# Chunked scan of a Mamba-2 layer: one exponential from PSUM, fused state decay, 64-column pairs, new call order

### Which function is being tuned?

```python
# graph layer (per core x: 2048 x 128; adj: 2048 x 2048)
A = relu((adj + adj.T) * 0.5); d = sum(A, 1) ** -0.5
x = x + relu((I - d[:, None] * A * d[None, :]) @ (layernorm(x) @ W))
# Mamba-2 layer on layernorm(x); L = 2048, chunks of 128, 4 heads of 64, state of 64
z, xBC, dt = split(layernorm(x) @ W_in)
xh, B, C = split(silu(causal_conv4(xBC)))
dt = softplus(dt + dt_bias); cum = cumsum(dt * -exp(A_log))      # within a chunk, falling
Lmat = exp(cum[l] - cum[s]) where l >= s, else 0
Y = (C B^T * Lmat) @ (xh * dt)  +  (C * exp(cum)) @ state_before  + D * xh
state = state_before * exp(cum[-1]) + B^T @ (exp(cum[-1] - cum) * xh * dt)
x = x + rmsnorm(Y * silu(z)) @ W_out @ W_lin + b_lin
```

### What was edited?

`Lx` is now one Exp per head straight from PSUM with the bias `ncum` (the cumulative sum negated); what lies on the wrong side of the mask gets 1e30 from a bf16 identity matmul ahead of the four differences, so that its exponential is 0. `decayed_g` takes min(Lx, 1) times C·B from PSUM; the Relu pass and the masking of C·B are gone. The decay of the state is part of the DVE instruction that adds the chunk's part, and GpSimd has none. `xdtb` and `state` are stored without zero halves; a chunk end is five pairs of matmuls, each of a pair writing its own 64 PSUM partitions. `chunk_in` transposes all 128 rows of B and C, and multiplies with a zero-padded copy of C (`CG`), which one more DMA for each group fills. The calls of every engine, those of the graph stage too, stand in a new order.

```diff
 def decay_l(h, c):
+    t_.matmul(p_diff[:, :], identb[:, :], over(below[:, :], 1, H), start=True, stop=False, skip_group_check=True)
     for hh in range(H):
         ins = t_.matmul(p_diff[:, hh * P:(hh + 1) * P], over(minus[:, c * H + hh, 0], 1, P), cumT[:, h, :],
-                        start=True, stop=True)
+                        start=False, stop=True, skip_group_check=True)
-def fall_l(h, c):
-    for hh in range(H):
-        ins = a_.activation(Lx[:, cb, hh, :], p_diff[:, hh * P:(hh + 1) * P], ACT.Relu, bias=cum_s[...])
 def exp_l(h, c):
-    a_.activation(Lx[:, cb, :, :], Lx[:, cb, :, :], ACT.Exp, scale=-1.0).then_inc(l_exp, 1)
+    for hh in range(H):
+        ins = a_.activation(Lx[:, cb, hh, :], p_diff[:, hh * P:(hh + 1) * P], ACT.Exp, scale=-1.0,
+                            bias=ncum[:, h, c * H + hh:c * H + hh + 1])
-def masked_g(h, c):
-    v_.tensor_tensor(Gx[:, cb, :], p_tg[cb][:, 320:448], upper[:, :], ALU.mult).then_inc(gx_done, 1)
 def decayed_g(h, c):
-    v_.tensor_tensor(Mx[:, cb, :, :], over(Gx[:, cb, :], 1, H), Lx[:, cb, :, :], ALU.mult)
+    v_.scalar_tensor_tensor(Mx[:, cb, :, :], Lx[:, cb, :, :], 1.0, over(p_tg[cb][:, 384:512], 1, H),
+                            ALU.min, ALU.mult)
-def decayed_state(h, c):                      # GpSimd
-    g_.tensor_tensor(state[:, 1 - cb, :, :], state[:, cb, :, :], over(Ex[:, cb, :, P - 1], 2, P), ALU.mult)
 def next_state(h, c):                         # VectorE
-    for hh in range(2):
-        rows = slice(hh * DS, (hh + 1) * DS)
-        own = state[rows, 1 - cb, :, hh * HD:(hh + 1) * HD]
-        ins = v_.tensor_tensor(own, own, p_y[rows, 2 * P:3 * P].rearrange("p (j d) -> p j d", j=2), ALU.add)
+    for j in range(2):
+        ins = v_.scalar_tensor_tensor(state[:, 1 - cb, j, :], state[:, cb, j, :], Ex[:, cb, j, P - 1:P],
+                                      p_y[:, 2 * P + j * HD:2 * P + (j + 1) * HD], ALU.mult, ALU.add)
 def chunk_in(h, c):
-    t_.transpose(tg[:, DI:DI + DS], xs[0:DS, 2, cs], ident[0:DS, 0:DS])
-    t_.matmul(tg[:, 320:448], xs[0:DS, 2, cs], CC[0:DS, cs], start=True, stop=True)
+    t_.transpose(tg[:, DI:DI + P], xs[:, 2, cs], ident[:, :])
+    t_.matmul(tg[:, 384:512], xs[:, 2, cs], CG[:, h % 2, c * P:(c + 1) * P], start=True, stop=True)
 def chunk_out(h, c):
     for j in range(2):
-        t_.matmul(y, xp[:, 4 * j * HD:4 * j * HD + P], Mx[:, cb, 2 * j, :], start=True, stop=False)
-        t_.matmul(y, xp[:, (4 * j + 1) * HD:(4 * j + 1) * HD + P], Mx[:, cb, 2 * j + 1, :], ...)
-        t_.matmul(y, state[:, cb, j, :], CE[:, cb, j, :], start=False, stop=True)
+        for hh in range(2):
+            half_y = p_y[hh * HD:(hh + 1) * HD, j * P:(j + 1) * P]
+            t_.matmul(half_y, xdtb[:, cb, 2 * j + hh, :], Mx[:, cb, 2 * j + hh, :], start=(j == 0), stop=False)
     for hh in range(2):
-        ins = t_.matmul(p_y[:, 2 * P:3 * P], Bp[:, cb, (1 - hh) * DS:(1 - hh) * DS + P], xdd[:, cb, hh, :, :]...)
+        t_.matmul(p_y[hh * HD:(hh + 1) * HD, 2 * P:3 * P], xdtb[:, cb, H, :], xdd[:, cb, hh, :, :]...)
+    pe.wait_ge(ce_done, n + 1)
+    for j in range(2):
+        for hh in range(2):
+            rows = slice(hh * HD, (hh + 1) * HD)
+            ins = t_.matmul(p_y[rows, j * P:(j + 1) * P], state[rows, cb, j, :], CE[rows, cb, j, :], ...)
```

More of the change, by code:

```diff
@@ L169, in gnn_mamba @@
         CE = room[:, at0 + 2 * H * P:at0 + 2 * H * P + 4 * P].rearrange("p (a j l) -> p a j l", a=2, j=2)
+        CG = sb("CG", [P, 2, GT])
         Mx = sb("Mx", [P, 2, H, P])
-        Gx = sb("Gx", [P, 2, P])
+        below = sb("below", [P, P], BF16)
         Ex = sb("Ex", [P, 2, 2, P])
         xdd = sb("xdd", [P, 2, 2, 2, HD])
[L174 to L177, removed]
+        xdtb = sb("xdtb", [P, 2, H + 1, HD])
+        state = sb("state", [P, 2, 2, HD])
         w_late = sb("w_late", [P, sum(LATE.values())])
@@ L257, in gnn_mamba @@
         silu_done = [sem(f"silu_done{i}") for i in range(5)]
[L258 removed]
+        cc_in, cg_in = [sem(f"cc_in{hh}") for hh in range(2)], sem("cg_in")
         g_mm, diff_mm, e_mm, mid_mm = sem("g_mm"), sem("diff_mm"), sem("e_mm"), sem("mid_mm")
[L260 removed]
+        e_exp, l_exp = sem("e_exp"), sem("l_exp")
         ce_done, xdd_done = sem("ce_done"), sem("xdd_done")
         xdt_done, m_done, yst_done = sem("xdt_done"), sem("m_done"), sem("yst_done")
[L263 removed]
+        state_done = sem("state_done")
         gate_done, late_gate_done, sq_done = ([sem(f"{n}{j}") for j in range(2)] for n in ("gate_done", "late_gate_done", "sq_done"))
@@ L345, in _ @@
                 pool.wait_ge(zeroed, 3 + part)
+            g_.tensor_copy(identb[:, :], ident[:, :]).then_inc(consts_pool, 1)
             g_.memset(dA[:, :], 0.0)
-            g_.memset(state[:, :, :, :], 0.0)
-            g_.memset(dtv[:, :, :, :], 1.0)
-            g_.tensor_copy(identb[:, :], ident[:, :]).then_inc(consts_pool, 1)
+            g_.memset(cumT[:, :, :], 0.0)
+            g_.memset(CG[:, :, :], 0.0)
+            g_.memset(state[:, 0, :, :], 0.0)
+            g_.memset(dtv[:, :, :, :], 1.0).then_inc(consts_pool, 1)
             def scales(j):
@@ L587, in cum_t @@
                 act.wait_ge(parts_mm, f + 1)
-                a_.activation(cumT[:, f, :], p_cumT, ACT.Copy).then_inc(cumT_done, 1)
+                a_.activation(cumT[0:48, f, :], p_cumT, ACT.Copy).then_inc(cumT_done, 1)
             def tap3(p, i):
@@ L647, in _ @@
             relu(5)
-            mirrored(0)
             relu(6)
             mirrored(1)
+            table(ACT.Exp, 3)
             relu(7)
             mirrored(2)
+            table(ACT.Exp, 1)
             relu(8)
@@ L723, in _ @@
             normed_t(1)
+            table(ACT.Silu, 0)
+            exp_e(0, 0)
+            exp_dt(1)
+            tap3(1, 0)
             graph_product(2)
+            exp_l(0, 1)
+            tap3(1, 2)
             exp_e(0, 1)
[L726 to L729, removed]
+            cum_t(1)
             exp_e(0, 2)
[L731 to L734, removed]
             exp_l(0, 2)
-            exp_e(0, 3)
@@ L737, in _ @@
[L737 to L746, removed]
+            tap3(1, 1)
+            exp_l(0, 3)
+            table(ACT.Silu, 2)
+            silu_z(1, 1)
+            silu_x(1, 0)
+            norm2(2)
+            silu_z(1, 0)
+            normed_t(2)
+            exp_l(1, 0)
+            exp_e(0, 3)
@@ L747, in _ @@
+            table(ACT.Exp, 7)
+            exp_dt(2)
+            silu_x(1, 2)
             silu_x(1, 1)
-            silu_x(1, 2)
-            table(ACT.Exp, 5)
-            exp_dt(2)
             tap3(2, 0)
-            exp_l(1, 0)
-            exp_e(1, 0)
-            fall_l(1, 1)
             graph_product(3)
             exp_l(1, 1)
+            exp_e(1, 0)
+            cum_t(2)
+            tap3(2, 2)
+            square(0, 1)
+            exp_e(1, 1)
             square(0, 0)
-            table(ACT.Exp, 1)
@@ L759, in _ @@
-            cum_t(2)
+            exp_l(1, 2)
             tap3(2, 1)
[L761 to L766, removed]
+            exp_l(1, 3)
             exp_e(1, 2)
-            exp_l(1, 3)
+            norm2(3)
             exp_e(1, 3)
+            silu_x(2, 0)
             silu_z(2, 0)
-            norm2(3)
-            table(ACT.Silu, 2)
+            normed_t(3)
+            silu_z(2, 1)
@@ L773, in _ @@
+            silu_x(2, 2)
             silu_x(2, 1)
[L774 to L779, removed]
+            exp_dt(3)
+            exp_e(2, 0)
             exp_l(2, 0)
+            exp_l(2, 1)
+            tap3(3, 0)
             square(1, 1)
-            exp_e(2, 0)
-            fall_l(2, 1)
-            exp_dt(3)
+            exp_l(2, 2)
+            exp_e(2, 1)
             square(1, 0)
-            tap3(3, 0)
@@ L787, in _ @@
-            fall_l(2, 2)
-            exp_e(2, 1)
-            table(ACT.Exp, 3)
-            exp_l(2, 1)
-            exp_l(2, 2)
             tap3(3, 2)
-            fall_l(2, 3)
+            tap3(3, 1)
             exp_l(2, 3)
+            table(ACT.Exp, 5)
+            cum_t(3)
             exp_e(2, 2)
-            tap3(3, 1)
+            exp_l(3, 0)
             exp_e(2, 3)
-            silu_z(3, 1)
+            silu_x(3, 0)
             silu_z(3, 0)
-            silu_x(3, 0)
-            cum_t(3)
@@ L805, in _ @@
             exp_e(3, 0)
-            fall_l(3, 1)
-            exp_l(3, 0)
-            table(ACT.Exp, 7)
+            exp_l(3, 1)
             square(2, 1)
-            exp_l(3, 1)
             square(2, 0)
+            exp_l(3, 2)
             exp_e(3, 1)
-            fall_l(3, 2)
-            exp_l(3, 2)
             exp_e(3, 2)
-            fall_l(3, 3)
             exp_l(3, 3)
             exp_e(3, 3)
+            silu_z(3, 1)
             square(3, 0)
@@ L822, in _ @@
             square(4, 0)
+            table(ACT.Silu, 4)
+            square(5, 0)
             square(5, 1)
-            square(5, 0)
+            table(ACT.Silu, 6)
         @block.vector
@@ L1068, in result @@
```

(272 more changed lines are left out.)

380 lines of the change are left out of this document (153 added, 227 removed).

### What does the profiler show before the change?

One profiled execution on the slowest core, in us unless ns is written; L12 is line 12 of the kernel. 1 busy time (PEld: TensorE's weight loads), 2 busy tenths in 40 slices (PEclk: granted clock), 3 DMA queues, 4 the chain that ended last, 5 costly groups with the idle time before them and its releaser, 6 DMA issues.

```text
span 206.3 us, 3306 instructions; the slowest of 8 cores (197.6 to 206.3 us)
## 1 busy us (share of the span) xinstructions
PE 173.1 (84%) x920; PEld 115.2 (56%) x920; DVE 143.9 (70%) x447; ACT 126.5 (61%) x326; POOL 94.8 (46%) x128
## 2 busy tenths in 40 slices
PE   0000987599999999989999999979999999999983
PEld 0000434446555554345467676739788766878882
DVE  0308638664586883338866899896889899995782
ACT  2204344467856981246896979845499979396610
POOL 8404305022325582240521282385476949458962
PEclk9999999889999999999997999995999999999999
DMA  5999999999997300000020001000002100210011
GB/s 105 299 163 350 335 318 293 316 323 319 295 324 250 108 3 2 0 0 0 0 54 0 2 0 44 12 0 0 0 3 51 51 5 2 51 53 1 2 53 53
DMA packets 11154, 21.86 MB, mean 106 GB/s; under 512 B 1152, under 2 KB 4352, under 8 KB 11136
## 3 DMA queue, kind: packets, MB, share of 16 engines
q1 hardware_dynamic: 11136, 21.65, 35.5%
HBM read 19.55 MB, written 1.05 MB: 100 GB/s over the span
## 4 chain that ended last, share of the span: by engine, by line
PE 45%; DVE 18%; DMA 16%; issue 10%; ACT 5%; POOL 4%; SPq 1%; POOLq 0%; DVEq 0%
DMA work<-in_adj_t 16%; PE bank L1403 16%; PE bank L1394 5%; PE bank L1472 4%; DVE graph L992 3%; PE bank L1529 2%; PE bank L1530 2%; PE bank L1535 2%; PE bank L1565 2%; PE bank L1532 2%; PE bank L1425 2%; DVE Mx L1022 2%; DVE state L1033 2%; DVE graph L1042 2%; PE bank L1514 2%
## 5 line engine op out<-in xcount | busy, mean ns | idle before, releaser
L1403 PE MATMUL bank<-graph,xd 128*128 128x512 f32 x128 | 64.3, 628 | 3.1 <-DVE xd L871 3.0
L1403 PEld LDWEIGHTS bank<-graph,xd 128*128 128x128 f32 x128 | 23.6, 203 | 25.0 <-issue 23.5
L537 ACT ACTIVATE graph<-graph 128x512 f32<-128x512 f32 (+7 forms) x26 | 19.8, 761 | 28.7 <-DVE graph L844 28.7
L1394 PE MATMUL bank<-ident,graph 128*128 128x128 f32 x120 | 17.5, 284 | 21.7 <-ACT graph L537 21.7
L355 POOL TENSOR_TENSOR rsd<-deg,half 128x1 f32<-128x1 f32 x16 | 12.4, 774 | 48.1 <-DVE deg L857 48.0
L1394 PEld LDWEIGHTS bank<-ident,graph 128*128 128x128 f32 x120 | 14.5, 144 | 31.2 <-ACT graph L537 17.3
L844 DVE TENSOR_TENSOR graph<-graph,work 128x512 f32<-128x512 f32 (+7 forms) x26 | 22.3, 865 | 11.4 <-DMA work<-in_adj_t 11.4
L992 DVE SCALAR_TENSOR_TENSOR graph<-graph,w_late 128x512 f32<-128x512 f32 x36 | 28.5, 815 | 0.9 <-ACT graph L597 0.8
L1472 PE MATMUL bank<-xnT,w_late 128*128 128x512 f32 x40 | 22.3, 648 | 0.7 <-ACT graph L597 0.6
L544 ACT ACTIVATE graph<-bank 128x512 f32<-128x512 f32 (+3 forms) x36 | 18.6, 520 | 5.8 <-PE bank L1394 5.8
L413 POOL TENSOR_TENSOR state<-state,Ex 128x256 f32<-128x256 f32 x15 | 10.7, 714 | 20.9 <-ACT Ex L615 9.5
(11 more groups left out here) (114 smaller groups left out, 357.4 us busy)
## 6 DMA issues: line engine op xcount, KB each, us to landing
graph<-in_adj SPq DMA_DIRECT2D x5, 448.0 KB, 11.6
work<-in_adj_t SPq DMA_DIRECT2D x5, 448.0 KB, 12.0
graph<-in_adj SPq DMA_DIRECT2D x5, 384.0 KB, 13.7
work<-in_adj_t SPq DMA_DIRECT2D x5, 384.0 KB, 14.2
graph<-in_adj SPq DMA_DIRECT2D x5, 320.0 KB, 12.0
work<-in_adj_t SPq DMA_DIRECT2D x5, 320.0 KB, 10.6
graph<-in_adj SPq DMA_DIRECT2D x6, 256.0 KB, 6.0
work<-in_adj_t SPq DMA_DIRECT2D x6, 256.0 KB, 6.7
```

The costliest lines, as they stand in the source:

```text
L537: a_.activation(cols, cols, ACT.Relu, accum_out=rsp[:, j, slot:slot + 1]).then_inc(relu_done, 1)
L1394: ins = t_.transpose(p_mir[m % 4][:, (i - i0) * P:(i - i0 + 1) * P], S_[:, i, k * P:(k + 1) * P], ident[:, :])
L1403: ins = t_.matmul(p_lap[q][:, :], xd[:, k, :], S_[:, k, q * LT:(q + 1) * LT], start=(k == 0), stop=(k == KT - 1))
```

### How long did it take before?

| what | value |
|---|---|
| time, median of 3 (lowest, highest) | 205.69 us (204.79, 206.29) |
| the profiled execution's own time | 207.8 us |
| its span on the slowest core (all cores) | 206.3 us (197.6 to 206.3) |
| busy: PE, DVE, ACT, POOL | 173.1, 143.9, 126.5, 94.8 us |
| chain that ended last: PE, DVE, DMA, issue, ACT, POOL | 45, 18, 16, 10, 5, 4% |

### Faster or slower?

The kernel now needs 5.9% less time.

The changed kernel takes 193.75 us (median of 4 runs, 193.07 to 194.49) against 205.99 us of the kernel before (median of 4, 204.79 to 206.44): a ratio of 0.941, 95% interval 0.937 to 0.944. That is 12.2 us less, where 5 us less was forecast. In the profiled executions the spans of the cores are 188.5 to 192.8 us, where they were 197.6 to 206.3 us.

What follows compares the result with a forecast made beforehand. TensorE and VectorE were taken to bound the chunk stage together, ScalarE close behind. From 205.7 us, less 3 (VectorE), 2 (TensorE) and 1 (ScalarE chain), plus 1 (table switches), came 200.7 us, range 194 to 206.5 us.

Steps and rivals of the forecast that it cites:

- The product "keeps 512 elements": VectorE's multiply in each chunk: it keeps 512 elements, so its time was taken as equal, no gain or loss.
- The state update, taken as equal too: VectorE's state update in each chunk: it stays two small instructions, so its time was taken as equal.
- Two thirds of the 4.5 us of masking on VectorE, 3 us: Masking of C·B, 0.284 us in 16 chunks, leaves VectorE; about two thirds lie where VectorE sets the pace: 3 us gained.
- GpSimd's decay of the state, said not to set the end for long, 0 us: GpSimd loses the decay of the state, 10.7 us; it does not set the end for long, so no gain counted.
- 1 us for the shorter chain through ScalarE: The 0.643 us exponential over SBUF no longer stands between a chunk's differences and product: 1 us gained.
- TensorE, 2 us of a net 5.5: TensorE in 16 chunks: pairs gain 11 us, mask costs 3.7, transpose 1.8; of net 5.5 us, 2 count, as engines alternate.
- Overlap: Chunk end on TensorE: five overlapping pairs take 1.1 us against 1.8; without overlap, ten calls take 2.2, kernel about 208 us.
- 0.1 us a chunk for the wider transpose, 1.8 us: TensorE's wider transpose in each chunk: adds about 0.1 us, 1.8 us in all.
- More switches of ScalarE's tables take back 1 us: ScalarE: more table switches between Exp and Silu cost 1 us.
- "The new order may cost or give something", 0 us: The new call order of the engines: may cost or give something; no time entered in the sum.

### Why was the prediction wrong?

The direction was right, the size was not: 200.7 us was forecast (194 to 206.5), 193.75 us was measured, a gain of 12.2 us where 5 us was forecast.

**Main cause.** The gain needs the new operations and the new order together, and in that order the largest single piece is an operand that the forecast took as no change: the product of decay and C·B now reads C·B from PSUM. With this operand alone changed back to a masked copy in SBUF (and the wait for that copy), the kernel took 205.75 us; with the same masking instruction executed but not read, 194.45 us. That is about 11 us, near the size of the whole gain. The product itself has 3.9 us of it, since its mean length went from 679 to 920 ns in 16 chunks; over all its instructions VectorE was busy 144.9 instead of 137.1 us, and GpSimd 83.1 instead of 79.6 us. The product ran up to 1,567 ns beside GpSimd instructions, but never over 689 ns with C·B in PSUM. The Trainium skill, "SBUF — State Buffer", section "Who interferes with whom", states this rule: a VectorE instruction with two SBUF inputs contends with a GpSimd instruction that reads SBUF, and one with at most one SBUF input, outside the modes that use both ports, does not. The lengths here agree: up to 1,567 ns against 689 ns.

**Neither the operations nor the order is the gain by itself.** With the new operations in the old call order the kernel took 225.1 us, with the old operations in the new order 217.4 us; the kernel before took 206 to 207 us beside them. Against the changed kernel, the old operations cost 23.7 us in the new order. Undone one at a time in that order: the product's second operand about 11 us, the decay of the state on GpSimd 9.5 us, the second exponential pass on ScalarE 6.0 us, full-width matmuls at the chunk end 6.0 us. The masking instruction itself cost 0.7 us, which is not clear of the noise between the runs. These add up to about 33 us, so they overlap, and they are prices in an order laid for the new operations. The product with both operands in SBUF took 765 ns in the mean in the old order and 932 ns when the old operations stood in the new one. So part of the 11 us was already avoided in the kernel before, and how the 12.2 us split between the parts has no single answer.

Step by step:

- *The product "keeps 512 elements", taken as equal, 0 us.* This is the step that failed most. The product keeps its elements, but one of its two inputs moved from SBUF to PSUM, and that input changed back cost about 11 us. Against the kernel before, the product fell from 12.2 to 10.8 us of busy time. The state update, taken as equal too, fell from 8.4 to 7.0 us.
- *Two thirds of the 4.5 us of masking on VectorE, 3 us.* Wrong in the other direction: the masking instruction put back cost 0.7 us, so VectorE's busy share of over 90% did not mean that work there passes to the end.
- *GpSimd's decay of the state, said not to set the end for long, 0 us.* Wrong: with it put back the kernel took 203.3 us, 9.5 us more, though GpSimd is busy 42% of the changed kernel's span (67% in the 25 us from 150 us). Its 10.1 us ran beside small VectorE links of the softplus that took 426 ns in the mean instead of 172, and lengthened the chain of the state; their shares weren't separated.
- *1 us for the shorter chain through ScalarE.* Mis-sized: the second pass, put back with its 10.1 us of ScalarE, cost 6.0 us.
- *TensorE, 2 us of a net 5.5.* Overlap was rightly held the likelier case. A chunk end takes 1.39 us instead of 1.98 (0.6 us saved, 0.7 forecast), and the mask 0.23 us as forecast. With the wide matmuls put back, 0.7 us a chunk, the kernel took 199.8 us, 6.0 us more; the six calls concerned took 1.51 us there, one after the other, and 0.80 us as three pairs. The Trainium skill, "TensorE: Matmul & The Clock Gate", section "Part 3: Packing small matmuls — row/col tiling", says that small matmuls on different parts of the array run together; the trace agrees with these 1.51 and 0.80 us.
- *0.1 us a chunk for the wider transpose, 1.8 us.* The sign was wrong. The transpose takes 0.11 us at either width, but the step from a 128-row call to a 64-row one took 0.20 instead of 0.11 us, and the C·B product on 64 rows 0.28 to 0.37 instead of 0.22 us. With 128 rows in all of them the four calls at a chunk's start take 0.55 to 0.64 us in most chunks instead of 0.70 to 0.85, and the calls that were 48 rows wide lose 0.08 us ahead of a 128-row call. An estimate from these rows is 3 to 5 us less for TensorE in 16 chunks, where 1.8 us more was forecast. What of it reaches the end was not measured.
- *More switches of ScalarE's tables take back 1 us.* There are 12 table loads instead of 9 over the whole kernel, 3.8 us of ScalarE; what of it reaches the end wasn't measured.
- *The clock was left out.* The slowest core of before had its granted clock at 0.86 in the 25 us from 125 us, the slowest core of after at 1.00 there. Cores of before that held 1.000 in the mean of the whole kernel spanned 197.1 to 202.4 us (median 198.6), such cores of after 187.4 to 192.0 us (median 188.8): about 10 of the 12 us are there without the clock. In the run with the masked copy read from SBUF, TensorE was busy 2.71 of 5 us, and then ran 5 us at 0.52. Its cores at 1.000 had a median of 199.2 us, against 190.6 us with the copy unread, so 8.6 of the 11 us are there without the clock.
- *"The new order may cost or give something", 0 us.* The order had to change: the first pass over the differences is now the exponential. In the old order it came late and TensorE waited 12.1 us at the mask matmul. Moving it early left 2.3 us of that wait, and 218.7 us instead of 225.1. The granted clock there was 0.95 to 0.96 in the mean of the cores, against 0.98 of the kernel before. What else the new order gives was not separated.

### What carries over to other kernels?

When VectorE and GpSimd both read SBUF, look at the spread of one instruction's length and not only its busy time: here the product with a maximum of 1,567 ns and a median of 797 ns stood for about 11 us, and its operand could stay in PSUM, where it already was. Price a change of operations only together with the order it needs: the same functions gave 193.8 and 225.1 us in two orders. A busy share of 90% does not say that added work is paid in full (4.5 us more cost 0.7 us), nor a share of 42% that it is free (10.1 us more on GpSimd cost 9.5 us).

### What did the runs show that was not expected?

- A 128x512 fp32 VectorE product with one input in SBUF and one in PSUM: 672 to 689 ns. Both in SBUF with GpSimd at work: 691 to 1,567 ns.
- Five pairs of fp32 matmuls, each of a pair writing 64 PSUM partitions, took 1.39 us at a granted clock of 1.00; ten in a row at 0.22 us would be 2.2 us, an estimate.
- An fp32 transpose of 128 columns advanced TensorE by 0.11 us (142.20 to 142.31), half of an fp32 matmul of the same width.
- The step from a TensorE call on 128 rows to one on 64, or from 48 rows to 128, took 0.20 us where the same step between 128-row calls took 0.11 or 0.12 us.
